# A Mamba layer beside a four-bit feed-forward layer on eight cores: x's scales and quotients moved ahead of the weights', and two input transfers swapped

## The chip, the cores and the metric

The kernel runs on the 8 cores of one Trainium2 chip. Each core takes two of the 16 sequences of x (512 tokens of 128 features) and a copy of all weights; the cores exchange nothing. The metric is the device time in microseconds of the slowest core; lower is better.

## The reference

With xn the layer-normed x, the output is x + mamba(xn) + ffn(xn), in float32. What matters of it:

```python
def fp4_quant_dequant(x):                     # blocks of 16 along the last dim
    scale = jnp.maximum(jnp.max(jnp.abs(xb), axis=-1, keepdims=True) / 6.0, 1e-12)
    q = _GRID[jnp.searchsorted(_MID, jnp.abs(xb / scale))] * jnp.sign(xb) * scale

def ffn(x):                                   # fp4_linear: both operands through fp4_quant_dequant
    return fp4_linear(silu(fp4_linear(x, w_gate)) * fp4_linear(x, w_up), w_down)

def mamba(x):
    x_in, z = split(x @ in_proj_w.T)
    x_in = silu(causal_conv(x_in, conv_w, taps=4) + conv_b)
    delta_in, Bp, Cp = split(x_in @ x_proj_w.T)
    delta = softplus(delta_in @ dt_proj_w.T + dt_proj_b)
    # for every token: h = exp(delta * A) * h + delta * Bp * x_in;  y = h . Cp + D * x_in
    return (y * silu(z)) @ out_proj_w.T
```

## The kernel before

Five engines work from queues written out by hand, and semaphores order them. The channels of the Mamba layer (256) are two halves of 128 partitions, its 16 states are worked through in steps of four for each half (8 steps, 32 scans), and the feed-forward layer is fitted into the gaps. The change is in the first 20 us, before the first scan.

**The transfers.** SyncE issues the loads one after another: x (L277), x_proj (L278), in_proj (L279), the convolution's taps (L280), the weights of the feed-forward layer (L283 to L286), and smaller ones. ScalarE's queue issues dt_proj. TensorE multiplies x_proj by dt_proj (L812, into deltaT), and turns in_proj (L789 on in_nat). The semaphore of x_proj's transfer, xp_in, is counted up and nobody waits for it: in_proj's, waited for before, is issued later.

**x.** VectorE norms x (L474 to L491) into xn. TensorE turns it, ScalarE moves it to xnT. The convolution is made in two ways at once. For channel half 1, TensorE makes in_proj's product into misc_ps[1] (L795), and VectorE does the taps: L515 for the first, and three times L520, which reads misc_ps (PSUM) and conv_x (SBUF). For half 0, ScalarE scales in_proj's weights by the taps (L372), TensorE turns them, ScalarE moves them to convT, and TensorE adds four products in misc_ps[0] (L795, "misc_ps<-xnT,convT", the tap products below). ScalarE then makes x_in from half 1 (L391, waits for VectorE's last L520) and from half 0 (L394, waits for the tap products). TensorE makes B's and C's rows from x_in (L843, one pair of matmuls for half 1, then one for half 0) and delta (L795, "y_ps<-x_in,deltaT"); from these come dt, u, the first dbx (L562) and the first scan (L573).

**The quantization.** One tile holds a scale's three stages: the largest absolute value of each block of 16 (L235), a sixth of it (L232), its reciprocal (L233), which is then multiplied by -(1 - 2^-22) (L234). VectorE makes these, for x (qx_scale, 32 blocks to a partition) and for the three weights together (ffn_scale, 70 blocks). GpSimd multiplies the values by the last (L236, the quotients), VectorE rounds them in three operations (L237, L240, L241), GpSimd multiplies by the scale (L243). The counts: qx_v and qw_v go up with every step of VectorE, qx_p and qw_p with GpSimd's.

**The order before.** VectorE reduces x (L235), waits for the feed-forward weights, makes all four steps of their scales, and then does the convolution, with one of x's three small steps in front of each L520:

```python
for k in range(1, TAPS):
    dve.wait_ge(qx_v, k)
    (small_scale, small_rcp, small_shrink)[k - 1](dve, qx_scale).then_inc(qx_v, 1)
    dve.wait_ge(conv_step, k)
    dve.scalar_tensor_tensor(out=conv_x[:, :, k:], ...).then_inc(conv_step, 1)
```

GpSimd's queue has the weights' quotients first, then x's. TensorE's queue is: dt_proj turned, one product to keep busy, in_proj turned, xn turned, three of four x_proj products, in_proj's product for VectorE, the taps turned, the fourth x_proj product, small columns, the tap products, then L843.

Of the kernel before, what the change touches and what calls it, by code (L numbers as in the profile page):

```python
# [21 lines left out]
P = 128  # L22
# [28 lines left out]
def mamba_ffn_program(nc, x, in_proj_w, conv_w, conv_b, x_proj_w, dt_proj_w, dt_proj_b, A_log, D,  # L51
# [11 lines left out]
    with ExitStack() as ctx:  # L63
# [19 lines left out]
        in_nat = sb("in_nat", [P, 4, P])  # L83
# [32 lines left out]
        qx_scale = sb("qx_scale", [P, 3, TOK // QBLK])  # L116
# [30 lines left out]
        in_in = sem("in_in")  # L147
        xp_in = sem("xp_in")
# [35 lines left out]
        qx_v = sem("qx_v")  # L184
        qx_p = sem("qx_p")
# [62 lines left out]
        X_ = (qx_scale, flat(xn[:, :, :]), qx[:, :], qx_step[:, :])  # L248
# [26 lines left out]
        @block.sync  # L275
        def _(sp):
            sp.dma_start(x_sb[:, :, :], x_t).then_inc(x_loaded, 16)  # L277
            sp.dma_start(xp_nat[:, :, :], x_proj_w[0:DI, :].rearrange("(c p) k -> p c k", p=P)).then_inc(xp_in, 16)  # L278
            sp.dma_start(in_nat[:, :, :], in_proj_w.rearrange("(c p) k -> p c k", p=P)).then_inc(in_in, 16)  # L279
            sp.dma_start(conv_col[:, :, :], conv_w.rearrange("(c p) o k -> p c (o k)", p=P)).then_inc(conv_in, 16)  # L280
            for m, w in enumerate((w_gate, w_up)):
                col = 3 * m * P
                sp.dma_start(ffn_nat[:, col:col + 2 * P].rearrange("p (c k) -> p c k", c=2),  # L283
                             w[0:2 * P, :].rearrange("(c p) k -> p c k", p=P)).then_inc(ffn_in, 16)
                sp.dma_start(ffn_nat[0:HID - 2 * P, col + 2 * P:col + 3 * P], w[2 * P:HID, :]).then_inc(ffn_in, 16)
            sp.dma_start(ffn_nat[:, 6 * P:WQ], w_down).then_inc(ffn_in, 16)  # L286
            sp.dma_start(xp_bc_nat[:, :], x_proj_w[DI:DI + 2 * STATES, :]).then_inc(small_in, 16)
            for i, src in enumerate((conv_b, dt_proj_b, D)):
                sp.dma_start(cols_nat[HALVES * i:HALVES * i + HALVES, :], src.rearrange("(c p) -> c p", p=P)).then_inc(small_in, 16)
            sp.dma_start(wo_nat[:, :], out_proj_w).then_inc(small_in, 16)  # L290
            sp.dma_start(A_col[:, :, :], A_log.rearrange("(c p) s -> p c s", p=P)).then_inc(a_in, 16)
            sp.wait_ge(c_sb_zeroed, 1)
            sp.dma_start(c_dram, c_diag[:, :, :]).then_inc(c_zeroed, 16)

            def spread(rows, s0, done):
                for p in range(PAIRS):
                    sp.dma_start(rows[:, 2 * p:2 * p + 2, :], bc_dram[s0 + 2 * p:s0 + 2 * p + 2, :].partition_broadcast(P)
                                 ).then_inc(done[p], 16)


            sp.wait_ge(moved["bc"], 1)
            sp.dma_start(bc_dram, bc_rows[:, :]).then_inc(bc_stored, 16)
            sp.wait_ge(bc_stored, 16)
            spread(b_rows[:, SG:2 * SG, :], SG, b_loaded[1])
            sp.wait_ge(c_zeroed, 16)
            for sg in range(NSG):
                s0 = STATES + SG * sg
                sp.dma_start(c_diagonal(sg), bc_rows[s0:s0 + SG, :].rearrange("s (k o) -> s k o", o=OFFS)
                             ).then_inc(c_stored, 16)

            spread(b_rows[:, 2 * SG:3 * SG, :], 2 * SG, b_loaded[2])
            sp.wait_ge(c_stored, 16 * NSG)
            sp.dma_start(c_diag[:, 0:1, :], c_dram[:, 0:1, :]).then_inc(c_loaded[0], 16)
            spread(b_rows[:, 3 * SG:4 * SG, :], 3 * SG, b_loaded[3])
            sp.dma_start(c_diag[:, 1:4, :], c_dram[:, 1:4, :]).then_inc(c_loaded[1], 16)
            spread(b_rows[:, 0:SG, :], 0, b_loaded[0])
            sp.wait_ge(dbx_done, PAIRS * NSG)
            spread(c_rows, 2 * STATES - SG, [c_rows_loaded] * PAIRS)

            for i in range(2):  # L320
                sp.wait_ge(out_done, i + 1)
                sp.dma_start(out_t[:, 2 * i:2 * i + 2, :], x_sb[:, 2 * i:2 * i + 2, :]).then_inc(out_stored, 16)
            sp.wait_ge(out_stored, 32)
# [146 lines left out]
        def _(dve):  # L470
# [31 lines left out]
                small_shrink(dve, sc).then_inc(s, 1)  # L502

            dve.wait_ge(ln_step, 16)
            largest(dve, *X_[0:2]).then_inc(qx_v, 1)
            dve.wait_ge(ffn_in, 16 * 5)
            dve.wait_ge(pad_zeroed, 2)
            scales(qw_v, ffn_scale, W_[1])
# [5 lines left out]
            x1 = seqs(misc_ps[1][:, :])  # L514
            dve.tensor_scalar(conv_x[:, :, :], x1, tap(TAPS - 1), None, ALU.mult).then_inc(conv_step, 1)  # L515
            for k in range(1, TAPS):
                dve.wait_ge(qx_v, k)
                (small_scale, small_rcp, small_shrink)[k - 1](dve, qx_scale).then_inc(qx_v, 1)
                dve.wait_ge(conv_step, k)
                dve.scalar_tensor_tensor(out=conv_x[:, :, k:], in0=x1[:, :, 0:SEQ - k], scalar=tap(TAPS - 1 - k),  # L520
                                         in1=conv_x[:, :, k:], op0=ALU.mult, op1=ALU.add).then_inc(conv_step, 1)
# [158 lines left out]
        @block.gpsimd  # L680
        def _(pool):
            pool.memset(ident[:, :], 0.0).then_inc(ident_ready, 1)
            pool.wait_ge(ident_ready, 1)
            pool.affine_select(out=ident[:, :], in_=ident[:, :], compare_op=ALU.not_equal, fill=1.0, base=0,  # L684
                               pattern=[[-1, P]], channel_multiplier=1).then_inc(ident_ready, 1)
            pool.memset(xnT[:, :, 0:PAD], 0.0).then_inc(pad_zeroed, 1)

            pool.wait_ge(pad_zeroed, 1)
            for m in range(2):
                last = pool.memset(ffn_nat[HID - 2 * P:P, (3 * m + 2) * P:(3 * m + 3) * P], 0.0)  # L690
            last.then_inc(pad_zeroed, 1)
            pool.wait_ge(pad_zeroed, 2)
            pool.memset(c_diag[:, :, :], 0.0).then_inc(c_sb_zeroed, 1)


            pool.wait_ge(qw_v, 4)
            by_rcp(pool, *W_[0:3]).then_inc(qw_p, 1)
            pool.wait_ge(qx_v, 4)
            by_rcp(pool, *X_[0:3]).then_inc(qx_p, 1)
            pool.wait_ge(qw_v, 7)  # L700
            by_scale(pool, ffn_scale[:, :, 0:3 * P // QBLK], W_gate[0]).then_inc(qw_p, 1)
            pool.wait_ge(qx_v, 7)
            by_scale(pool, X_[0], X_[2]).then_inc(qx_p, 1)
            pool.wait_ge(qw_v, 8)
            for c0, c1 in ((3 * P, 6 * P), (6 * P, WQ)):
                by_scale(pool, ffn_scale[:, :, c0 // QBLK:c1 // QBLK], ffn_q[:, c0:c1]).then_inc(qw_p, 1)

            def times_b(n):

                half, sg = n // NSG, n % NSG  # L710
                if n == 1 or n == NSG:
                    pool.wait_ge(u_done[half], 1)
                for p in range(PAIRS):
                    if n <= NSG:
                        pool.wait_ge(b_loaded[sg][p], 16)
                    if n >= 3:
                        pool.wait_ge(scan_done, SG * (n - 3) + 2 * (p + 1))
                    pool.tensor_tensor(dbx[n % 3][:, 2 * p:2 * p + 2, :], u[:, half, :].unsqueeze(1).broadcast_to([P, 2, TOK]),  # L718
                                       b_rows[:, SG * sg + 2 * p:SG * sg + 2 * p + 2, :], ALU.mult).then_inc(dbx_done, 1)

            for n in range(1, STEPS):
                times_b(n)
                if n == 1:
                    pool.wait_ge(dt_done, 2)
                    pool.tensor_tensor(u[:, 1, :], dt[:, 1, :], x_in[:, 1, :], ALU.mult).then_inc(u_done[1], 1)
                if n == 3:
                    pool.wait_ge(qh_v, 5)
                    pool.wait_ge(turned_down, 1)
                    by_rcp(pool, *H_[0:3]).then_inc(qh_p, 1)
                if n == 5:  # L730
                    pool.wait_ge(qh_v, 11)
                    by_scale(pool, H_[0], H_[2]).then_inc(qh_p, 1)
            pool.wait_ge(moved["z"], 2)
            pool.wait_ge(c_rows_loaded, 16 * PAIRS)
            pool.tensor_tensor(c_rows[:, 2:4, :], c_rows[:, 2:4, :], silu_z[:, 1, :].unsqueeze(1).broadcast_to([P, 2, TOK]),
                               ALU.mult).then_inc(c_gated, 1)
            pool.wait_ge(multiplied, 2)
            pool.tensor_tensor(prod[:, 0, :], prod[:, 0, :], prod[:, 1, :], ALU.add).then_inc(added_p, 1)
# [3 lines left out]
        def _(pe):  # L742
# [74 lines left out]
                last = pe.transpose(turn_ps[0][:, t * P:t * P + P], xn[:, t, :], ident[:, :])  # L817
            last.then_inc(made["xnT"], 1)
            pe.wait_ge(moved_dtw, 1)
            for kb, c in ((0, 0), (0, 1), (1, 0)):  # L820
                delta_weights(kb, c)

# [176 lines left out]
```

## Time and profile before

| | us |
|---|---|
| median of 3 runs | 88.09 (87.54 to 88.56) |
| the profiled execution, its own time | 88.25 |
| span of its slowest core (core 0) | 86.5 |
| spans of all cores | 83.8 to 86.5 |
| busy on core 0: TensorE, VectorE | 72.4, 72.6 |
| busy on core 0: ScalarE, GpSimd | 57.6, 53.9 |

The page is that of the slowest core; the trace holds all eight. A line of a timeline gives the start and the length in us, the engine, the line of the kernel, the operation, the tile written and those read, partitions x elements, and how many instructions are merged in it; in brackets stands how long the engine had been idle before it and what ended the idle time. Times count from the start of the core's span. A float32 matmul of the program is more than one instruction in the trace. Two instructions of an engine may overlap by some hundredths where one drains.

### The profile page before, as it was taken

How to read it: one execution, taken by the hardware profiler on the slowest of the kernel's cores; microseconds unless marked ns; L12 is line 12 of the kernel's file. 1: busy time of each engine (PE TensorE's matmuls, PEld its weight loads, DVE VectorE, ACT ScalarE, POOL GpSimd, SP SyncE). 2: the span in 40 equal slices, each digit the busy share in tenths (PEclk: the TensorE clock that was granted, in tenths of full speed). 3: DMA queues.
4: the chain of work that ended last, by engine and by line, in shares of the span. 5: the costliest groups of instructions: out<-in, count | busy, mean ns of one | idle time of the engine just before them, and what ended most of it. 6: DMA issues, size and time to landing. Idle time of an engine off the chain costs nothing.

```text
span 86.5 us, 1546 instructions; the slowest of 8 cores (83.8 to 86.5 us)
## 1 busy us (share of the span) xinstructions
PE 72.4 (84%) x587; PEld 49.2 (57%) x587; DVE 72.6 (84%) x105; ACT 57.6 (67%) x103; POOL 53.9 (62%) x35
## 2 busy tenths in 40 slices
PE   2993999729999899986299999499579999899970
PEld 2360855114333545674279585284469989797960
DVE  0068189999944999999999989999998999999950
ACT  5012779165539999998786979485569999876000
POOL 5700007240993699893398899997299999945000
PEclk9999999996599999999965999999999999999999
DMA  0978940000118789734995000085000000000004
GB/s 18 293 196 217 408 168 8 0 0 0 30 49 226 224 186 272 173 121 176 392 401 226 9 8 0 0 250 235 0 8 0 0 0 0 8 0 0 0 0 121
DMA packets 6258, 9.56 MB, mean 111 GB/s; under 512 B 1510, under 2 KB 4556, under 8 KB 6124
## 3 DMA queue, kind: packets, MB, share of 16 engines
q1 hardware_dynamic: 5980, 9.22, 33.2%
q10 hardware_dynamic: 272, 0.26, 0.9%
q8 instruction: 4, 0.07, 0.4%
q14 instruction: 2, 0.02, 0.1%
HBM read 8.07 MB, written 1.41 MB: 110 GB/s over the span
## 4 chain that ended last, share of the span: by engine, by line
PE 39%; DVE 28%; ACT 11%; issue 8%; DMA 7%; SPq 4%; ACTq 0%; DVEq 0%
DVE hs L573 11%; PE misc_ps L795 7%; PE turn_ps L754 7%; DMA fp_values<-in_L_ffn_w_down 7%; ACT hT L352 5%; PE y_ps L777 4%; ACT dA_ps L345 4%; PE y_ps L795 3%; PE turn_ps L795 3%; PE y_ps L843 3%; PE misc_ps L903 2%; DVE conv_x L520 2%; DVE dbx L562 2%; DVE fp_quotients L241 2%; PE misc_ps L783 2%
## 5 line engine op out<-in xcount | busy, mean ns | idle before, releaser
L718 POOL TENSOR_TENSOR dbx<-u,b_rows 128x1024 f32<-128x1024 f32 x14 | 33.0, 2388 | 5.1 <-DMA b_rows<-bc_rows_dram 5.1
L573 DVE TENSOR_TENSOR_SCAN hs<-dA_ps,dbx 128x512 f32<-128x512 f32 x30 | 35.2, 1208 | 0.5 <-ACT dA_ps L345 0.3
L345 ACT ACTIVATE dA_ps<-dt,A_col 128x510 f32<-128x510 f32 x30 | 20.7, 703 | 5.9 <-DVE hs L573 5.9
L754 PE MATMUL turn_ps<-ident,hs 128*128 128x128 f32 x112 | 16.8, 296 | 5.8 <-DVE hs L573 5.4
L754 PEld LDWEIGHTS turn_ps<-ident,hs 128*128 128x128 f32 x112 | 14.4, 197 | 8.8 <-DVE hs L573 6.9
L352 ACT COPY hT<-turn_ps 128x512 f32<-128x512 f32 x28 | 15.3, 600 | 1.6 <-PE turn_ps L754 1.3
L236 POOL TENSOR_TENSOR fp_quotients<-fp_values,ffn_scale 128x1120 f32<-128x1120 f32 x1 | 2.1, 2095 | 9.8 <-DVE ffn_scale L234 9.8
L777 PE MATMUL y_ps<-hT,c_diag 128*32 128x128 f32 x224 | 8.2, 294 | 0.0
L777 PEld LDWEIGHTS y_ps<-hT,c_diag 128*32 128x32 f32 x224 | 6.5, 145 | 0.8 <-issue 0.2
L243 POOL TENSOR_TENSOR fp_quotients<-fp_quotients,ffn_scale 128x384 f32<-128x384 f32 (+1 forms) x3 | 3.3, 1096 | 3.3 <-DVE fp_quotients L241 3.3
L801 PE MATMUL misc_ps<-ident 128*128 128x512 f32 x4 | 3.8, 1101 | 1.5 <-POOL ident L684 1.5
L474 DVE BATCH_NORM_STATS2 stats<-x_sb 128x6 f32<-128x128 f32 x4 | 0.9, 282 | 4.8 <-DMA x_sb<-in_L_attn_x 4.8
L843 PE MATMUL y_ps<-x_in,bcT 128*128 128x512 f32 x4 | 2.6, 780 | 2.1 <-ACT x_in L391 2.1
L243 POOL TENSOR_TENSOR fp_quotients<-fp_quotients,qh_scale 128x1408 f32<-128x1408 f32 x1 | 2.6, 2593 | 2.3 <-DVE fp_quotients L241 2.3
L783 PE MATMUL y_ps<-ident 128*128 128x512 f32 x8 | 3.8, 593 | 0.0
L795 PE MATMUL misc_ps<-xnT,convT 128*128 128x512 f32 x8 | 3.7, 604 | 0.0
L795 PE MATMUL misc_ps<-xnT,inT 128*128 128x512 f32 x6 | 3.1, 626 | 0.3 <-DVE dbx L562 0.3
L783 PE MATMUL misc_ps<-ident 128*128 128x512 f32 x6 | 3.2, 636 | 0.0
L236 POOL TENSOR_TENSOR fp_quotients<-fp_values,qh_scale 128x1408 f32<-128x1408 f32 x1 | 2.6, 2597 | 0.8 <-DVE hs L573 0.8
L235 DVE TENSOR_REDUCE ffn_scale<-fp_values 128x70 f32<-128x1120 f32 x1 | 1.3, 1321 | 2.0 <-DMA fp_values<-in_L_ffn_w_down 2.0
L898 PE MATMUL misc_ps<-downT,hqT 128*128 128x128 f32 (+1 forms) x24 | 3.0, 274 | 0.0
L795 PE MATMUL y_ps<-x_in,deltaT 128*128 128x512 f32 x4 | 3.0, 892 | 0.0
(149 smaller groups left out, 133.2 us busy)
## 6 DMA issues: line engine op xcount, KB each, us to landing
b_rows<-bc_rows_dram SPq DMA_DIRECT2D x10, 512.0 KB, 7.1
c_diag_dram<-c_diag SPq DMA_DIRECT2D x1, 1024.0 KB, 6.5
c_diag<-c_diag_dram SPq DMA_DIRECT2D x1, 768.0 KB, 13.5
x_sb<-in_L_attn_x SPq DMA_DIRECT2D x1, 256.0 KB, 4.1
dtw_nat<-in_L_attn_dt_proj_w ACTq DMA_DIRECT2D x1, 256.0 KB, 3.9
xp_nat<-in_L_attn_x_proj_w SPq DMA_DIRECT2D x1, 256.0 KB, 5.1
in_nat<-in_L_attn_in_proj_w SPq DMA_DIRECT2D x1, 256.0 KB, 6.9
c_diag<-c_diag_dram SPq DMA_DIRECT2D x1, 256.0 KB, 5.8
```

The source lines that it names most:

```text
L236: by_rcp = lambda eng, sc, src, q: eng.tensor_tensor(blk(q), blk(src), wide(sc, 2), ALU.mult)
L243: by_scale = lambda eng, sc, q: eng.tensor_tensor(blk(q), blk(q), wide(sc, 1), ALU.mult)
L345: act.activation(cols(dA_bank(m)[:, :]), cols(dt[:, half, :]), ACT.Exp, scale=A_col[:, half, s:s + 1]).then_inc(exp_done, 1)
L352: act.copy(hT[:, n % 2, 4 * q:4 * q + 4, :].rearrange("p o d -> p (o d)"), turn_ps[q % 2][:, :]).then_inc(hT_moved, 1)
L573: dve.tensor_tensor_scan(out=hs[n % 3][:, TOK * j:TOK * j + TOK], data0=dA_bank(m)[:, :], data1=dbx[n % 3][:, j, :], initial=0.0, op0=ALU. ...
L718: pool.tensor_tensor(dbx[n % 3][:, 2 * p:2 * p + 2, :], u[:, half, :].unsqueeze(1).broadcast_to([P, 2, TOK]), b_rows[:, SG * sg + 2 * p:SG ...
L754: last = pe.transpose(turn_ps[q % 2][:, o * P:o * P + P], cols[:, 4 * q + o, :], ident[:, :])
L777: last = pe.matmul(y, lhsT=by_off(c_diag[:, sg, :])[:, off, :], rhs=hT[:, n % 2, off, :], start=False, stop=(n in (NSG - 1, STEPS - 2) and ...
L783: last = pe.matmul(bank_in[:, :], lhsT=ident[:, :], rhs=ident[:, :].unsqueeze(1).broadcast_to([P, TILES, P]), start=True, stop=True)
L795: last = pe.matmul(ps, lhsT=l, rhs=r, start=(k == 0), stop=(k == len(lhs) - 1))
L801: pe.matmul(misc_ps[0][:, :], lhsT=ident[:, :], rhs=ident[:, :].unsqueeze(1).broadcast_to([P, TILES, P]), start=True, stop=True)
L843: last = pe.matmul(y_ps[0][:, :], lhsT=bcT[:, k, :, :].rearrange("p r m -> p (r m)"), rhs=x_in[:, k, :], start=(i == 0), stop=(i == 1))
```

## The change

x_proj's and in_proj's loads change places in SyncE's queue, and TensorE now waits for x_proj's. VectorE makes all four steps of x's scales ahead of its wait for the weights, and the convolution stands alone. GpSimd takes x's quotients ahead of the weights'. Nothing else is changed, and every engine makes the same operations as before.

```diff
             sp.dma_start(x_sb[:, :, :], x_t).then_inc(x_loaded, 16)
+            sp.dma_start(in_nat[:, :, :], in_proj_w.rearrange("(c p) k -> p c k", p=P)).then_inc(in_in, 16)
             sp.dma_start(xp_nat[:, :, :], x_proj_w[0:DI, :].rearrange("(c p) k -> p c k", p=P)).then_inc(xp_in, 16)
-            sp.dma_start(in_nat[:, :, :], in_proj_w.rearrange("(c p) k -> p c k", p=P)).then_inc(in_in, 16)
...
             dve.wait_ge(ln_step, 16)
-            largest(dve, *X_[0:2]).then_inc(qx_v, 1)
+            scales(qx_v, X_[0], X_[1])
             dve.wait_ge(ffn_in, 16 * 5)
             dve.wait_ge(pad_zeroed, 2)
             scales(qw_v, ffn_scale, W_[1])
...
             for k in range(1, TAPS):
-                dve.wait_ge(qx_v, k)
-                (small_scale, small_rcp, small_shrink)[k - 1](dve, qx_scale).then_inc(qx_v, 1)
                 dve.wait_ge(conv_step, k)
...
+            pool.wait_ge(qx_v, 4)
+            by_rcp(pool, *X_[0:3]).then_inc(qx_p, 1)
             pool.wait_ge(qw_v, 4)
             by_rcp(pool, *W_[0:3]).then_inc(qw_p, 1)
-            pool.wait_ge(qx_v, 4)
-            by_rcp(pool, *X_[0:3]).then_inc(qx_p, 1)
...
             pe.wait_ge(moved_dtw, 1)
+            pe.wait_ge(xp_in, 16)
             for kb, c in ((0, 0), (0, 1), (1, 0)):
                 delta_weights(kb, c)
```

## Rows read from the trace of the kernel before

**Rows 1.** The cores: span from first to last instruction, mean granted clock.

```profile
core 0: 86.5 us, clock 0.961
core 1: 84.7 us, clock 0.980
...
core 5: 84.6 us, clock 1.000
```

**Rows 2.** The chain of waits of core 0: start, length, what.

```profile
14.16 1.56 DVE qx_scale L232
```

**Rows 3.** The timeline of core 0, VectorE, from 11 to 56 us.

```profile
11.09 1.32 DVE L235 TENSOR_REDUCE ffn_scale<-fp_values 128x70 f32<-128x1120 f32 x1 [2.03 <-DMA fp_values<-in_L_ffn_w_down]
...
16.29 0.34 DVE L233 RECIPROCAL qx_scale<-qx_scale 128x32 f32<-128x32 f32 x1
...
17.11 0.17 DVE L234 TENSOR_SCALAR qx_scale<-qx_scale 128x32 f32<-128x32 f32 x1
17.23 0.74 DVE L520 SCALAR_TENSOR_TENSOR conv_x<-misc_ps,conv_col,conv_x 128x506 f32<-128x506 f32 x1
...
22.18 1.56 DVE L241 SCALAR_TENSOR_TENSOR fp_quotients<-fp_steps,fp_quotients 128x736 f32<-128x736 f32 x1
...
30.24 1.22 DVE L573 TENSOR_TENSOR_SCAN hs<-dA_ps,dbx 128x512 f32<-128x512 f32 x1
...
55.50 0.86 DVE L241 SCALAR_TENSOR_TENSOR fp_quotients<-misc_ps,fp_quotients 128x704 f32<-128x704 f32 x1
```

**Rows 4.** The timeline of core 0, GpSimd, from 13 to 60 us.

```profile
13.59 2.10 POOL L236 TENSOR_TENSOR fp_quotients<-fp_values,ffn_scale 128x1120 f32<-128x1120 f32 x1 [9.79 <-DVE ffn_scale L234]
17.36 1.06 POOL L236 TENSOR_TENSOR qx<-xn,qx_scale 128x512 f32<-128x512 f32 x1 [1.68 <-DVE qx_scale L234]
...
50.48 9.44 POOL L718 TENSOR_TENSOR dbx<-u,b_rows 128x1024 f32<-128x1024 f32 x4
```

**Rows 5.** The timeline of core 0, TensorE, from 13 to 22 us.

```profile
13.12 3.70 PE L795 MATMUL misc_ps<-xnT,convT 128*128 128x512 f32 x8
18.94 2.59 PE L843 MATMUL y_ps<-x_in,bcT 128*128 128x512 f32 x4 [2.12 <-ACT x_in L391]
```

**Rows 6.** One stretch of core 0: length, busy by engine, granted clock, DMA.

```profile
20.00:21.00 1.00, 1.00 (x3) 0.40 (x2) 1.00 (x2) 0.67 (x1) 0.00 (x0) 0.56 0.00 0
```

**Rows 7.** The timeline of core 3, TensorE.

```profile
18.35 1.96 PE L843 MATMUL y_ps<-x_in,bcT 128*128 128x512 f32 x4 [1.86 <-ACT x_in L391]
```

**Rows 8.** The timelines of core 1: TensorE, and VectorE's first scan.

```profile
10.94 1.47 PE L812 MATMUL dA_ps<-dtwT,xp_nat 128*128 128x256 f32 x6
...
14.39 3.70 PE L795 MATMUL misc_ps<-xnT,convT 128*128 128x512 f32 x8
18.96 1.96 PE L843 MATMUL y_ps<-x_in,bcT 128*128 128x512 f32 x4 [0.88 <-ACT x_in L391]
...
28.57 1.21 DVE L573 TENSOR_TENSOR_SCAN hs<-dA_ps,dbx 128x512 f32<-128x512 f32 x1
```

**Rows 9.** The timelines of core 5: VectorE's first instruction, TensorE, the first scan.

```profile
7.21 0.87 DVE L474 BATCH_NORM_STATS2 stats<-x_sb 128x6 f32<-128x128 f32 x4 [7.21 <-DMA x_sb<-in_L_attn_x]
...
9.65 0.85 PE L789 MATMUL y_ps<-ident,in_nat 128*128 128x128 f32 x3
11.15 2.36 PE L812 MATMUL dA_ps<-dtwT,xp_nat 128*128 128x256 f32 x6
...
15.48 3.70 PE L795 MATMUL misc_ps<-xnT,convT 128*128 128x512 f32 x8
19.20 1.96 PE L843 MATMUL y_ps<-x_in,bcT 128*128 128x512 f32 x4
...
28.81 1.21 DVE L573 TENSOR_TENSOR_SCAN hs<-dA_ps,dbx 128x512 f32<-128x512 f32 x1
```

**Rows 10.** DMA issues of core 0: engine, count, KB, us to landing.

```profile
xp_nat<-in_L_attn_x_proj_w SPq DMA_DIRECT2D x1, 256.0 KB, 5.1
in_nat<-in_L_attn_in_proj_w SPq DMA_DIRECT2D x1, 256.0 KB, 6.9
```

## The prediction

> **What bounds the kernel now.** I read the list of cores first [rows 1]: the slowest core, core 0, ends at 86.5 us, core 1 at 84.7, core 5 at 84.6. The time of this execution is 88.25 us, so 1.75 us lie around the slowest span; the runs shown have a median of 88.09, which is 0.16 less. I work out spans and then add 1.75 - 0.16 = 1.59.
>
> The chain of waits of core 0 comes second [rows 2]. It is to be read for a small thing in a bad place: between VectorE's first and second step of the half of the convolution that it makes stands the second step of x's scales, L232, with 1.56 us for 128x32 values. The like operation L234 on the same tile takes 0.17 [rows 3]. The timeline of GpSimd says what it waited for: the quotients of the weights run from 13.59 for 2.10, to 15.69, and L232 ends at 15.72 [rows 4]. So VectorE stands behind GpSimd for the part of SBUF's access that the two share, and the chain from L520 by ScalarE's SiLU to TensorE's L843 stands with it.
>
> Third comes TensorE on core 0 [rows 5]: the tap products end at 13.12 + 3.70 = 16.82, and L843 begins at 18.94, after 2.12 us of waiting for x_in. The stretches show what follows: the granted clock is 0.56 from 20 to 21 us, that is the lower of its two levels, 1.2 of 2.4 GHz, for part of it [rows 6]. L843 takes 2.59 there; on core 3, with a wait of 1.86, it takes 1.96 [rows 7].
>
> Fourth come the cores where x itself lands late. On core 1 the tap products end at 14.39 + 3.70 = 18.09 and L843 starts at 18.96, after 0.88 [rows 8]. On core 5 they end at 15.48 + 3.70 = 19.18 and L843 starts at 19.20 with no wait [rows 9]: there VectorE is no bound at all. From L843's start to the first scan (L573) it is 28.57 - 18.96 = 9.61 on core 1, 28.81 - 19.20 = 9.61 on core 5, and 30.24 - 18.94 = 11.30 on core 0 [rows 3, 5, 8, 9]. The 1.69 between them is the price of the lower clock on core 0. From the first scan to the end it is 56.3, 56.1 and 55.8 us on cores 0, 1 and 5: whatever the first scan wins, the end wins, to within some 0.3.
>
> **The change, part by part.** *Scales of x at once.* On core 0 VectorE idles 2.03 us for the last weights before its reduction at 11.09 [rows 3]. Three small steps go in there: 0.17 + 0.34 + 0.17 and three hand-overs, some 0.8 us, all hidden. Where x lands late that cover is gone (on core 5 x arrives at 7.21 [rows 9]), and the same 0.8 then stands ahead of the weights' reduction. Off the path go the 1.56 of L232 and, in the chain, what L233 and L234 took between the steps; but L520 must then wait for its own predecessor, so I take 1.6 of a possible 1.56 to 1.9. VectorE's last L520 on core 0 ends near 17.97 - 1.6 = 16.4. On late cores the net is 1.6 - 0.8 = 0.8.
>
> Do the L520s now meet the weights' quotients in the stall's stead? They run from 14.2 to 16.4, beside GpSimd's 13.59 to 15.69. Two rows disagree at first sight. L241 with 736 columns and both inputs in SBUF took 1.56 beside GpSimd. L241 with one input in PSUM (misc_ps) took 0.86 for 704 columns while GpSimd worked without a break [rows 3, 4]. L520 reads misc_ps and conv_x, so it is like the second; and its last one, from 17.23, ran its 0.74 beside the quotients of x from 17.36, which took 1.06 [rows 3, 4]. I take no stall; the other end, a wait to 15.69, gives back the whole 1.6 and is a rival.
>
> The Trainium skill, page "SBUF — State Buffer", section "Who interferes with whom", draws the same line: a VectorE instruction with at most one SBUF input and outside the two-port modes does not contend, one with two SBUF inputs does. By it the gain of 1.6 stands; were one SBUF input enough, it would be zero. The PSUM rows agree with the first, which is why that rival gets a small chance.
>
> *Quotients of x first on GpSimd.* Its queue holds the weights' quotients behind the new wait. On core 0 x's quotients (1.06) can run near 9.9 to 11, before the weights' scales exist. On late cores they start with the weights' reduction, and 1.06 is less than its 1.32 [rows 3, 4], so the weights' L232 finds GpSimd free again by 0.2 us. If it did not, the weights' scales would be up to 1.06 late; on core 5 VectorE has more than that in hand before 19.18. Cost taken: nothing. VectorE's four-bit steps follow the convolution and move forward with it, so u and the first dbx are not later than now.
>
> *in_proj's transfer ahead of x_proj's.* They are issued at 1.22 and 1.77 and land after 5.1 and 6.9 us on core 0, at 6.3 and 8.7 [rows 10]. Swapped, in_proj should land near 6.3 to 7 and x_proj near 8.7. What in_proj gains is hidden: on core 5 TensorE turns it at 9.65 straight from its queue with no wait [rows 9], and on core 0 the tap products are not what ends last. I take 0; up to about 1 us on core 0's tap products, which changes nothing of the slowest core. The new wait for xp_in stands in TensorE's queue ahead of the x_proj products, and behind it are the product for VectorE, the taps and all after. Those x_proj products start at 10.94 on core 1 and 11.15 on core 5 [rows 8, 9], over 2 us after 8.7; on core 0 they come after x's turning, at about the time of the landing. Cost 0; past the start it would be one for one.
>
> **The sum.** Core 0: L843 can start 1.6 earlier, at 17.35, after the tap products' 16.82, so TensorE waits 0.5 in place of 2.12 and I take it that the clock stays up: gain 1.6 + 1.69 = 3.3, end at 83.2. Core 1: L843 starts at 18.09 at the earliest, gain 0.87, end at 83.8; the first pair of its four matmuls lasts 0.98 (half of 1.96), and ScalarE, which waits for the same tap products, must make the other half in that time. Core 5: L843 starts with the end of its tap products as before, gain 0, end at 84.6. None of the other cores of each kind ends later than these. So the slowest core is one that x reaches late, with 84.6: **84.6 + 1.59 = 86.2 us**, against 88.1. Most of what core 0 wins is not seen in the time: a core that does not win takes its place.
>
> **The rivals.**
> *A late core without core 5's slow products.* Its six x_proj matmuls took 2.36, core 1's 1.47 [rows 8, 9]. In an execution where no late core has that, the slowest is core 1 with 83.8: 85.4 us. For it: one core of eight showed it. Against: one in eight is enough.
> *The stall moves into L520.* Core 0 keeps its 17.97, its wait and its low clock: 88.1 us, no change. For it: L241's 1.56. Against: the two PSUM rows.
> *The low clock was not the rule.* If the kernel before, beside which the change is timed, mostly runs without it, its slowest core is core 1 with 84.7, or 86.3 us, and 86.2 after is no difference. For it: core 3 kept its clock after 1.86 us of waiting. Against: the runs shown, 87.54 to 88.56, all lie above 86.3.
> *x_proj lands too late (slower).* TensorE stands at the new wait. On core 5 this costs one for one from 11.15 on; about 1.9 us later, at 13.05, core 5 is where core 0 was, and a wait of that length is also what cost core 0 its clock, 1.69 more: 84.6 + 1.9 + 1.7 = 88.2, or 89.8 us. For it: nothing bounds the landing but the rows of now. Against: x_proj's transfer would need 11.3 us from its issue, where the one in that place takes 6.9.
>
> **How the numbers follow.** Forecast 0.55, at 86.2 (its own range 85.5 to 86.9); late cores without slow products 0.17, at 85.4; low clock not the rule 0.13, also at 86.2 but without a difference; stall moved 0.10, at 88.1; x_proj late 0.05, at 89.8. Faster by over 1% (about what a measurement of this kernel can tell from no change): 0.55 + 0.17 = 0.72. Within 1%: 0.13 + 0.10 = 0.23. Slower: 0.05. The range goes down to 85.0, that is 85.4 less most of the half microsecond by which the runs shown scatter, and up to 87.6: a core like core 1 that loses its clock (83.8 + 1.7, or 87.1 us) and the same scatter. What is left out is the stall moved, x_proj late, and little else.
>
> **What would show it.** Right: L232 on qx_scale takes about 0.17 and lies before the weights' reduction on core 0; L520 keeps about 0.74 beside GpSimd's quotients; L843 follows the tap products within 0.6 us on every core; L843 takes 1.96 on every core; the slowest core is one with a late x. Wrong: L520s that end when GpSimd's quotients end; L843 still at 2.59 somewhere; a wait of TensorE on x_proj's transfer ahead of L812; or a core with an early x that still ends last.

## The result, and the profile after

The changed kernel takes 87.00 us in the median of 16 executions (85.67 to 89.57), the kernel before 87.98 beside it (87.14 to 89.39). The ratio is 0.984 [0.980, 0.988]: faster by 1.6%. The ratio leaves out executions in which the cores of a die show a lower clock, or which take over 1.5% longer than the fastest of their kernel; the profiled one is among them (cores 6 and 7 at 0.946), so only its cores 0 to 5 are read below. Over the executions that it uses the changed kernel's median is 86.11, to which the ratio puts 86.11 / 0.9842 = 87.5 before.

The profiled execution took 87.03 us, with 85.2 on its slowest core, so 1.83 lie around the span. Its list of cores:

```profile
core 0: 83.4 us, clock 0.980
core 1: 85.2 us, clock 0.960
...
core 3: 84.1 us, clock 0.980
...
core 6: 85.0 us, clock 0.946
```

Core 0, the slowest before with 86.5 [rows 1], is 3.1 us shorter. The slowest is now core 1, where x lands at 8.12 us. Lines have moved up a little: L520 is now L518, L573 L571, L795 L793, L812 L810 and L843 L842. The chain of waits of the changed kernel, on core 1:

```profile
0.75 7.35 DMA x_sb<-in_L_attn_x
...
12.38 0.19 DVE qx_scale L232
...
16.18 0.76 DVE conv_x L518
...
18.58 0.73 ACT x_in L391
19.45 1.96 PE y_ps L842 x4
```

The 1.56 of L232 [rows 2] is 0.19 (0.18 in the timeline). The chain still goes over VectorE, but it now begins with x's transfer and passes through x's own scales. The timeline of core 1 after, VectorE, GpSimd and TensorE:

```profile
8.12 0.88 DVE L474 BATCH_NORM_STATS2 stats<-x_sb 128x6 f32<-128x128 f32 x4 [8.12 <-DMA x_sb<-in_L_attn_x]
...
11.66 0.69 DVE L235 TENSOR_REDUCE qx_scale<-xn 128x32 f32<-128x512 f32 x1
12.38 0.18 DVE L232 TENSOR_SCALAR qx_scale<-qx_scale 128x32 f32<-128x32 f32 x1
...
13.08 1.31 DVE L235 TENSOR_REDUCE ffn_scale<-fp_values 128x70 f32<-128x1120 f32 x1
...
15.39 0.75 DVE L515 TENSOR_SCALAR conv_x<-misc_ps,conv_col 128x512 f32<-128x512 f32 x1
16.18 2.31 DVE L518 SCALAR_TENSOR_TENSOR conv_x<-misc_ps,conv_col,conv_x 128x510 f32<-128x510 f32 x3
...
13.25 1.06 POOL L236 TENSOR_TENSOR qx<-xn,qx_scale 128x512 f32<-128x512 f32 x1 [9.47 <-DVE qx_scale L234]
15.56 2.10 POOL L236 TENSOR_TENSOR fp_quotients<-fp_values,ffn_scale 128x1120 f32<-128x1120 f32 x1 [1.25 <-DVE ffn_scale L234]
...
15.29 3.70 PE L793 MATMUL misc_ps<-xnT,convT 128*128 128x512 f32 x8
19.45 1.96 PE L842 MATMUL y_ps<-x_in,bcT 128*128 128x512 f32 x4 [0.46 <-ACT x_in L391]
...
29.05 1.21 DVE L571 TENSOR_TENSOR_SCAN hs<-dA_ps,dbx 128x512 f32<-128x512 f32 x1
```

Three L518s take 2.31 in a row, from 16.18 to 18.49, beside GpSimd's quotients (15.56 to 17.66), so none waits. The tap products end at 15.29 + 3.70 = 18.99, and L842 begins 0.46 later, behind x_in: VectorE still ends last, but by less. L842 to the first scan is 29.05 - 19.45 = 9.60, as before [rows 8]. On core 0, TensorE and VectorE after:

```profile
9.57 1.53 PE L810 MATMUL dA_ps<-dtwT,xp_nat 128*128 128x256 f32 x6 [0.46 <-DMA xp_nat<-in_L_attn_x_proj_w]
...
17.65 1.96 PE L842 MATMUL y_ps<-x_in,bcT 128*128 128x512 f32 x4 [0.64 <-ACT x_in L391]
...
11.28 1.32 DVE L235 TENSOR_REDUCE ffn_scale<-fp_values 128x70 f32<-128x1120 f32 x1 [1.01 <-DMA fp_values<-in_L_ffn_w_down]
```

The wait of 2.12 ahead of L842 is 0.64, and its 2.59 [rows 5] is 1.96: the clock stayed up. The reduction's idle time of 2.03 [rows 3] has shrunk to 1.01: 0.8 of the difference is x's small steps (9.48 to 10.26); the rest is that x landed 0.38 later in this execution (5.22, before 4.84) and the weights only 0.19. And TensorE waits 0.46 for x_proj.

### The profile page after: what moved, and what is told of

It reads as the page before. It is cut to its first block, busy times and chain, and to the rows that moved or that the text cites. A ratio compares the mean times of both kernels' runs of the same rounds, so it can differ in the third digit from the quotient of the medians.

```text
span 85.2 us, 1547 instructions; the slowest of 8 cores (82.2 to 85.2 us)
## 1 busy us (share of the span) xinstructions
PE 71.4 (84%) x587; PEld 48.6 (57%) x587; DVE 71.2 (84%) x105; ACT 57.6 (68%) x103; POOL 54.1 (63%) x35
## 4 chain that ended last, share of the span: by engine, by line
PE 37%; DVE 31%; ACT 11%; DMA 9%; issue 8%; ACTq 0%; DVEq 0%
DVE hs L571 11%; DMA x_sb<-in_L_attn_x 9%; PE misc_ps L793 7%; PE turn_ps L752 7%; ACT hT L352 5%; PE y_ps L775 4%; ACT dA_ps L345 4%; PE turn_ps L793 3%; DVE conv_x L518 3%; PE misc_ps L902 2%; PE y_ps L842 2%; DVE dbx L560 2%; DVE fp_quotients L241 2%; PE misc_ps L781 2%; PE y_ps L793 2%
## 5 line engine op out<-in xcount | busy, mean ns | idle before, releaser
L571 DVE TENSOR_TENSOR_SCAN hs<-dA_ps,dbx 128x512 f32<-128x512 f32 x30 | 35.2, 1208 | 0.5 <-ACT dA_ps L345 0.3
L236 POOL TENSOR_TENSOR qx<-xn,qx_scale 128x512 f32<-128x512 f32 x1 | 1.1, 1058 | 9.5 <-DVE qx_scale L234 9.5
L243 POOL TENSOR_TENSOR fp_quotients<-fp_quotients,ffn_scale 128x384 f32<-128x384 f32 (+1 forms) x3 | 4.1, 1374 | 4.2 <-DVE fp_quotients L241 4.2
L793 PE MATMUL misc_ps<-xnT,convT 128*128 128x512 f32 x8 | 3.7, 604 | 0.0
L787 PE MATMUL turn_ps<-ident,dtw_nat 128*128 128x128 f32 x4 | 1.0, 386 | 2.9 <-DMA dtw_nat<-in_L_attn_dt_proj_w 2.9
L793 PE MATMUL misc_ps<-xnT,inT 128*128 128x512 f32 x6 | 3.0, 609 | 0.3 <-DVE dbx L560 0.3
L787 PEld LDWEIGHTS turn_ps<-ident,dtw_nat 128*128 128x128 f32 x4 | 0.6, 174 | 4.2 <-DMA dtw_nat<-in_L_attn_dt_proj_w 4.2
```

Source lines behind the costliest of these rows:

```text
L236: by_rcp = lambda eng, sc, src, q: eng.tensor_tensor(blk(q), blk(src), wide(sc, 2), ALU.mult)
L243: by_scale = lambda eng, sc, q: eng.tensor_tensor(blk(q), blk(q), wide(sc, 1), ALU.mult)
L571: dve.tensor_tensor_scan(out=hs[n % 3][:, TOK * j:TOK * j + TOK], data0=dA_bank(m)[:, :], data1=dbx[n % 3][:, j, :], initial=0.0, op0=ALU. ...
L793: last = pe.matmul(ps, lhsT=l, rhs=r, start=(k == 0), stop=(k == len(lhs) - 1))
```

## The experiments

All are read by ratio to the kernel before beside them. The first four ran together (before: 87.45), the next four (87.62), then two (87.28) and two (87.39). "Late cores" are those that x reaches after 6 us; the time from landing to the end is the core's span less that landing. The diffs are shortened, and lines in them that are not code name the operations.

**e1_order_only: the change without its transfers.** The changed kernel with x_proj ahead of in_proj again, and without the new wait.

```diff
-sp.dma_start(in_nat...)   # ahead of xp_nat
+sp.dma_start(in_nat...)   # behind xp_nat
-            pe.wait_ge(xp_in, 16)
```

> The changed kernel with the two transfers in the old order and without the new wait; VectorE's and GpSimd's new order stays. Theory (all of the gain is GpSimd no longer holding VectorE's small step): ratio to the kernel before 0.984, as the whole change, within 0.005; L843 waits about 0.5 us for x_in on every core and takes 1.96. Rival (in_proj's earlier landing carries part of the gain): ratio 0.99 or more.

86.17 us, 0.989 [0.983, 0.995]. On its late cores it is 77.1 us from x's landing to the end, and 11.32 or 11.33 to L841, which is the changed kernel's L842 (77.1 and 11.33 there on cores 1 and 3). Core 5:

```profile
6.92 0.88 DVE L474 BATCH_NORM_STATS2 stats<-x_sb 128x6 f32<-128x128 f32 x4 [6.92 <-DMA x_sb<-in_L_attn_x]
...
18.25 1.96 PE L841 MATMUL y_ps<-x_in,bcT 128*128 128x512 f32 x4 [0.45 <-ACT x_in L391]
```

The order of the scales makes most or all of the gain; the interval holds both the ratio expected and the rival's 0.99. The wait of 0.5 ahead of L841 that was expected on every core is missed: it is 0.07 to 0.94.

**e2_transfers_only: the transfers without the order.** The kernel before, with in_proj first and the wait for x_proj.

```diff
+            sp.dma_start(in_nat...)   # ahead of xp_nat
...
             pe.wait_ge(moved_dtw, 1)
+            pe.wait_ge(xp_in, 16)
```

> The kernel before with the two transfers swapped and the new wait of TensorE, nothing else. Theory: ratio 1.000 within 0.004; L232 on qx_scale still takes about 1.6 us, in_proj lands 1 to 2 us earlier and nothing uses it. Rival: ratio 0.995 or less. If the new wait costs, 1.005 or more.

87.46 us, 1.002 [0.997, 1.006]: nothing. Its TensorE timelines show something on the clock that I had not looked for. Core 0, then core 4:

```profile
18.39 3.45 PE L844 MATMUL y_ps<-x_in,bcT 128*128 128x512 f32 x4 [2.04 <-ACT x_in L391]
...
18.45 1.96 PE L844 MATMUL y_ps<-x_in,bcT 128*128 128x512 f32 x4 [2.21 <-ACT x_in L391]
```

After 2.04 us of waiting the four matmuls take 3.45; after 2.21, on another core, 1.96. The length of this wait alone does not say whether the clock falls.

**e3_gpsimd_waits: the stall taken away from the other side.** The kernel before, with GpSimd's quotients of the weights held back until x's scales are made.

```diff
+            pool.wait_ge(qx_v, 4)
             pool.wait_ge(qw_v, 4)
             by_rcp(pool, *W_[0:3]).then_inc(qw_p, 1)
```

> The kernel before with one wait more: GpSimd starts the weights' quotients only when all small steps of x's scales are done. VectorE's instructions and their order are those of before. Theory (L232 stands behind GpSimd's quotients): L232 takes about 0.2 in place of 1.6, the weights' quotients start some 2.5 us later, VectorE's last L520 ends about 1.5 earlier, and the ratio is 0.98 to 0.99 although GpSimd works later. Rival (L232 is slow by itself, or for what stands ahead of it on VectorE): it still takes about 1.6, and the ratio is 1.00 to 1.01.

88.73 us, 1.010 [1.001, 1.019]: slower. Core 0, VectorE, GpSimd and TensorE:

```profile
12.78 0.75 DVE L515 TENSOR_SCALAR conv_x<-misc_ps,conv_col 128x512 f32<-128x512 f32 x1
13.44 0.17 DVE L232 TENSOR_SCALAR qx_scale<-qx_scale 128x32 f32<-128x32 f32 x1
...
15.17 0.74 DVE L520 SCALAR_TENSOR_TENSOR conv_x<-misc_ps,conv_col,conv_x 128x506 f32<-128x506 f32 x1
17.44 1.58 DVE L237 TENSOR_SCALAR fp_steps<-fp_quotients 128x1120 int32<-128x1120 int32 x1 [1.52 <-POOL fp_quotients L236]
...
28.31 1.21 DVE L573 TENSOR_TENSOR_SCAN hs<-dA_ps,dbx 128x512 f32<-128x512 f32 x1
...
15.31 2.10 POOL L236 TENSOR_TENSOR fp_quotients<-fp_values,ffn_scale 128x1120 f32<-128x1120 f32 x1 [11.53 <-DVE qx_scale L234]
...
16.88 1.95 PE L844 MATMUL y_ps<-x_in,bcT 128*128 128x512 f32 x4 [0.27 <-ACT x_in L391]
27.18 3.78 PE L796 MATMUL misc_ps<-xnT,inT 128*128 128x512 f32 x4 [1.80 <-DVE dbx L562]
```

With GpSimd idle, L232 takes 0.17, so its 1.56 was GpSimd's doing: that cause is shown. L844 starts 2 us earlier than L843 did [rows 5]. But the weights' quotients run from 15.31 to 17.41 and VectorE's next queued step, L237, waits 1.52 for them, so that u and dbx are late: from L844 to the first scan it is 28.31 - 16.88 = 11.43, in place of 9.61, and TensorE then waits 1.80 for dbx. The same wait has moved behind L844. That alone gives the gain back. What makes e3 slower goes with the clock: behind waits of 1.52 to 1.81 for dbx the four L796 matmuls of this line take 2.93 to 3.78 on six cores, and from the first scan to the end these take 57.1 to 58.6 us; on cores 2 and 6 the matmuls keep 1.98 and 1.99, and the rest takes 55.9 and 55.6. Core 2:

```profile
27.42 1.98 PE L796 MATMUL misc_ps<-xnT,inT 128*128 128x512 f32 x4 [1.81 <-DVE dbx L562]
```

The order of GpSimd's queue is free only where x's scales are made early as well.

**e4_gap_filled: the low clock taken away by itself.** The kernel before, with one product without use to keep TensorE busy while it waits for x_in.

```diff
+            keep_warm(y_ps[1], 1)
             pe.wait_ge(moved_bcT, 1)
```

> The kernel before with one more product of the unit matrix (512 columns, 0.9 to 1 us, into a bank that is free) between the tap products and L843. The stall of VectorE stays. Theory (a good half of core 0's loss was the clock, lost in the 2 us of TensorE's wait): L843 takes 1.96 on every core, cores that lost their clock there win 1.7, cores with a late x lose 0.1 at most, and the ratio is 0.985 to 0.995. Rival (the clock falls there for another reason, or so rarely that it does not set the time): ratio 1.00 to 1.01, or L843 still at 2.5 somewhere.

87.18 us, 0.999 [0.995, 1.003]. L844 takes 1.96 on seven cores (1.88 on core 4), so none shows the lower clock there, and the time is the same. Core 5, TensorE:

```profile
17.87 1.02 PE L783 MATMUL y_ps<-ident 128*128 128x512 f32 x2
19.15 1.96 PE L844 MATMUL y_ps<-x_in,bcT 128*128 128x512 f32 x4 [0.26 <-ACT x_in L391]
```

The slowest cores here end at 85.3 and 85.0. So core 0's 86.5 [rows 1] is gone and the median is not. The mean clocks of all executions say more. In the profiles of the kernel before and of e2, the three cores whose L843 or L844 is slow (2.59, 3.05 and 3.45) have 0.960 or 0.961, the other 13 have 0.98 or more. Of the executions that the ratio uses, the last core has 0.961 or less in 7 of 16 of the kernel before (median 87.46; the other nine 86.76), and in 1 of 9 of e4, whose other eight take 87.03. So the executions with the low clock take some 0.7 more, less than the 1.69 that I counted for core 0, as the next core is close behind it; and the added product seems to cost about 0.3 elsewhere (from x's landing to the end e4's late cores take 77.6 to 78.5, those of e2 77.4 to 78.1). The mean does not say where the clock was low: core 1 of the changed kernel has its 0.960 with 0.50 to 0.70 between 8 and 12 us, ahead of L842.

**e5_changed_again and e6_scales_in_psum: the same stall avoided by where a tile lies.** e5 is the changed kernel. e6 is the kernel before in its old order, with e2's transfers, but with x's largest values and reciprocals in PSUM, so that each small step has one side there.

```diff
+            qx_max, qx_rcp = turn_ps[1][:, 0:32], turn_ps[1][:, 32:64]
+            dve.wait_ge(moved_dtw, 1)
+            dve.tensor_reduce(qx_max, ...)
...
-                (small_scale, small_rcp, small_shrink)[k - 1](dve, qx_scale)
+                # k = 1: qx_scale[1] <- qx_max;  k = 2: qx_rcp <- 1 / qx_scale[1];  k = 3: qx_scale[2] <- qx_rcp
```

> The changed kernel itself, beside the three others of this group. Ratio to the kernel before 0.984 to 0.99; on every core L842 starts 11.3 us after x's landing where x lands after 6.4 us.

> The kernel before with the two transfers swapped; VectorE's and GpSimd's order is the old one, x's small steps between the steps of the convolution, but the largest values of x and their reciprocals lie in PSUM, so that none of the three small steps has both its sides in SBUF. Theory (VectorE and GpSimd share a part of SBUF's access, and the small step waits for that alone): L232's place takes about 0.2 us beside GpSimd's quotients, the last L520 ends 3.1 us after L515's start, and since x's scales no longer stand ahead of the weights', cores with a late x start L843 with the tap products, about 10.9 us after x's landing, 0.4 earlier than in the changed kernel: ratio 0.98 to 0.985. Rival (the step waits for GpSimd for another reason, or x's later quotients give the gain back at L237): L232's place still takes 1.6, or the ratio is 0.995 or more.

e5: 85.89 us, 0.987 [0.982, 0.992]. e6: 85.49 us, 0.983 [0.978, 0.988]. Core 5 of e6, VectorE, GpSimd and TensorE:

```profile
7.01 0.87 DVE L474 BATCH_NORM_STATS2 stats<-x_sb 128x6 f32<-128x128 f32 x4 [7.01 <-DMA x_sb<-in_L_attn_x]
...
14.13 0.18 DVE L521 TENSOR_SCALAR qx_scale<-turn_ps 128x32 f32<-128x32 f32 x1
...
13.64 2.10 POOL L236 TENSOR_TENSOR fp_quotients<-fp_values,ffn_scale 128x1120 f32<-128x1120 f32 x1 [9.86 <-DVE ffn_scale L234]
...
14.25 3.70 PE L802 MATMUL misc_ps<-xnT,convT 128*128 128x512 f32 x8
17.79 2.07 PE L851 MATMUL y_ps<-x_in,bcT 128*128 128x512 f32 x4
```

The step of 32 columns takes 0.18 in the middle of GpSimd's 2.10. The old place between the convolution's steps costs nothing once the stall is gone, and L851 follows the tap products with no wait, 17.79 - 7.01 = 10.78 after x, where the changed kernel needs 11.33. Of that half microsecond the time shows no more than a hint: the two intervals overlap, and from x's landing to the end the late cores of e6 take 76.4 to 77.0 us, those of e5 76.7 to 77.1.

**e7_x_on_two_queues and e8_psum_and_two_queues: x itself earlier.** The changed kernel (e8: e6) with x's transfer in two halves, the second from ScalarE's queue ahead of dt_proj.

```diff
-            sp.dma_start(x_sb[:, :, :], x_t)
+            sp.dma_start(x_sb[:, 0:2, :], x_t[:, 0:2, :])
...
+            act.dma_start(x_sb[:, 2:4, :], x_t[:, 2:4, :])    # ahead of dtw_nat
```

> The changed kernel with x's transfer in two halves, one on SyncE's queue and one on ScalarE's, where it goes ahead of dt_proj's. Theory (what now sets the slowest core is the landing of x): x lands 0.5 to 2 us earlier on cores where it was late, dt_proj's later, and the slowest core's end moves with x's landing: ratio 0.965 to 0.98. Rival (x lands late for the traffic of all cores, not for dt_proj beside it; or dt_proj's turning is next): x's landing or L842's start do not move, ratio 0.984 to 0.99.

> Both of the two before together. Theory: the gains add, as one shortens what comes before x's landing and the other what comes after: ratio 0.96 to 0.975. Rival: the weights of the feed-forward layer land next, and nothing is left of one of the two: the ratio of the better one alone.

87.29 us, 1.004 [0.999, 1.008], and 87.50 us, 1.003 [0.997, 1.009]: a miss, all the gain is gone. Among the DMA issues of core 7 of e7, with the us to landing last, x is early:

```profile
dtw_nat<-in_L_attn_dt_proj_w ACTq DMA_DIRECT2D x1, 256.0 KB, 7.0
...
x_sb<-in_L_attn_x SPq DMA_DIRECT2D x1, 128.0 KB, 2.5
x_sb<-in_L_attn_x ACTq DMA_DIRECT2D x1, 128.0 KB, 3.0
```

And TensorE's timeline there says who is late next:

```profile
8.29 1.12 PE L788 MATMUL turn_ps<-ident,dtw_nat 128*128 128x128 f32 x4 [2.99 <-DMA dtw_nat<-in_L_attn_dt_proj_w]
...
11.54 1.06 PE L816 MATMUL turn_ps<-ident,xn 128*128 128x128 f32 x4
...
16.61 3.70 PE L794 MATMUL misc_ps<-xnT,convT 128*128 128x512 f32 x8
20.15 2.06 PE L843 MATMUL y_ps<-x_in,bcT 128*128 128x512 f32 x4
```

x was there at 3.77, but TensorE's queue has dt_proj's turning first, which stood 2.99 us for a transfer that had gone behind x's half; all else queued up behind it, and the tap products end at 20.31. The time of landing that was won for x was lost in a queue written for a late x.

**e9_x_first_everywhere, e10_queues_only, e11_x_first_again, e12_changed_beside: the queue turned round.** e9 and e11 are e7 with x first in the queues of TensorE and ScalarE too; e10 has only these queues, with x in one transfer; e12 is the changed kernel.

```diff
 # TensorE's queue, e9 to e11
-dt_proj turned, keep_warm x1, in_proj turned, xn turned, three x_proj products, in_proj's product
+keep_warm x2, xn turned, in_proj turned, dt_proj turned, in_proj's product, three x_proj products
 # ScalarE's copies
-dtwT, inT, two tap scalings, xnT, two tap scalings
+xnT, inT, dtwT, four tap scalings
```

> The changed kernel with x's transfer on two queues ahead of dt_proj's, as in the run before, and with TensorE's and ScalarE's queues in the order in which things then land: xn turned, in_proj turned, dt_proj turned, in_proj's product, x_proj's products. Theory (with x early, TensorE's queue behind dt_proj's landing was what set the start of L843): the tap products end near 16.5 us on every core, L843 starts at 17 to 17.7 with VectorE's convolution, which the feed-forward weights' landing then sets, and the ratio is 0.965 to 0.98. Rival (TensorE works the early part at the lower clock, or DMA traffic holds in_proj and the taps): the tap products end after 17.5, ratio 0.985 or more.

> The changed kernel with the new order of TensorE's and ScalarE's queues alone; x stays on one queue beside dt_proj. Theory (x's landing sets the cores where it is late, and dt_proj lands with it): L842 still starts about 11.3 us after x's landing there, ratio 0.984 to 0.99. Rival (the order alone carries the gain): ratio as in the run beside it.

> x on two queues with TensorE's and ScalarE's queues in the order of landing, beside the changed kernel on the same chip, as the two ratios so far (0.980 and 0.984 to 0.987, of different chips) leave open which is faster. Theory: its ratio to the kernel before is 0.004 to 0.01 below that of the changed kernel. Rival: the same within 0.003.

> The changed kernel beside the one before on the same chip: ratio to the kernel before 0.984 to 0.99.

e9: 85.13 us, 0.980 [0.975, 0.985]. e11: 84.96 us, 0.975 [0.970, 0.979], and e12 beside it 85.87 us, 0.984 [0.979, 0.989]. e10: 88.62 us, 1.003 [0.997, 1.009]; this ratio rests on 4 of its 13 executions, and over all of them the median is 1.5% above the 87.28 beside it. L841 starts 12.1 to 13.5 us after x's landing on its late cores, where 11.3 was expected. In e10 TensorE stands on xn instead, on core 1:

```profile
10.44 1.10 PE L810 MATMUL turn_ps<-ident,xn 128*128 128x128 f32 x4 [3.35 <-DVE xn L490]
```

Its stretches (length, busy by engine, granted clock, DMA) then show the lower clock, 1.2 of 2.4 GHz:

```profile
13.00:14.00 1.00, 1.00 (x2) 0.48 (x2) 0.96 (x2) 1.00 (x5) 0.84 (x1) 0.50 0.00 0
```

With both together no core is late. TensorE on core 4 of e11, its slowest:

```profile
12.59 3.70 PE L793 MATMUL misc_ps<-xnT,convT 128*128 128x512 f32 x8
17.28 1.96 PE L842 MATMUL y_ps<-x_in,bcT 128*128 128x512 f32 x4 [0.99 <-ACT x_in L391]
```

And from the list of cores of e11, its slowest and its fastest:

```profile
core 4: 83.0 us, clock 0.979
core 5: 82.2 us, clock 0.996
```

e12's cores reach from 82.4 to 83.8. In e11 x lands at 3.63 to 4.49 us, in e12 at 4.83 to 7.05. So an early x and queues written for it, together, take away most of the difference between cores and are worth about 0.9 us more (84.96 against 85.87; the intervals of the two just meet at 0.979, but five of e11's six executions, at 84.56 to 85.11, lie below all twelve of e12, which start at 85.27; the sixth took 90.4). Neither the transfer in two queues (e7) nor the turned queues (e10) is worth anything alone.

## Why the prediction was right or wrong

The time came out inside the range and on the side forecast: 86.2 was forecast, 87.00 measured over all executions, 86.11 over those that the ratio uses. The ratio was forecast as 86.2 / 88.09 = 0.979 and is 0.984. That 86.2 lies so near 86.11 is in part luck: its 84.6 stood for core 5's slow products, and what makes a core the last is another thing (below). The steps use these rows of the kernel before, VectorE on core 0, then on core 1:

```profile
13.41 0.74 DVE L515 TENSOR_SCALAR conv_x<-misc_ps,conv_col 128x512 f32<-128x512 f32 x1
...
6.99 0.87 DVE L474 BATCH_NORM_STATS2 stats<-x_sb 128x6 f32<-128x128 f32 x4 [6.99 <-DMA x_sb<-in_L_attn_x]
...
10.53 0.69 DVE L235 TENSOR_REDUCE qx_scale<-xn 128x32 f32<-128x512 f32 x1
11.13 1.31 DVE L235 TENSOR_REDUCE ffn_scale<-fp_values 128x70 f32<-128x1120 f32 x1
```

By steps:

- **The stall goes and does not move into L520: right.** e3 shows its cause, 0.17 with GpSimd held back. L518 runs at 2.31 for three beside the quotients. The Trainium skill, page "VectorE: DVE Perf Modes", section "Why PSUM operands drop a tier", adds that an operand in PSUM excludes the mode that needs both of SBUF's read ports; e6 agrees on the stalled instruction itself, 0.18 with one side in PSUM.
- **The term of 1.6, "of a possible 1.56 to 1.9": too large by a little.** I let the small steps' own time count towards it. Before, L515's start to the last L520's end was 17.97 - 13.41 = 4.56 on core 0, and after, on core 1, 18.49 - 15.39 = 3.10. With the small steps still in between but no stall (e3) it was 15.91 - 12.78 = 3.13: they lay in gaps in which each L520 waits for the one before. What was to be won was the stall alone, some 1.46.
- **0.8 for x's scales where x lands late: right.** On core 1, from the start of x's reduction to that of the weights' was 0.60 us before (10.53 to 11.13) and is 1.42 (11.66 to 13.08): 0.82.
- **Core 1's gain of 0.87: this step failed.** I let L843 start with the tap products' end, that is, I took VectorE's half for done by then. It is not: L518 ends at 18.49, ScalarE's SiLU follows, and L842 starts at 19.45, 0.96 later. By the trace of before (L520's end at 17.97, L843 at 18.94 on core 0) that way could have been added: core 1's gain is the net of the two terms above, 1.46 - 0.82 = 0.64. Measured from x's landing (6.99, then 8.12) to L843 or L842 (18.96, then 19.45): 11.97 before, 11.33 after, 0.64. Core 5, for which I had 0, wins as much, 11.99 before and 11.32 after. The sign that I gave, L842 within 0.6 of the tap products, holds on core 1 with 0.46 and is missed by a little on cores 0, 2 and 4, with 0.64 to 0.74.
- **The slowest core is one with a late x: right, for another reason.** I had core 5 at 84.6 because of six x_proj matmuls of 2.36. In the profile after no late core has them (1.47 on each of cores 1, 3 and 5); core 5 ends at 83.9, 76.87 after x's 7.03. Core 1 ends last because x landed there at 8.12, later than on any core before, and 8.12 + 77.08 = 85.2. So the rival without slow products had its condition right, and its price of 83.8 for a late core nearly fits where x lands at about 7 us (cores 3 and 5 here, 84.1 and 83.9; core 3 of e12, 83.8), though it rested on the 0.87 that failed. I treated the time of landing as fixed; in this profile it decides which of cores 0 to 5 ends last, and in e11, without late landings, the cores lie within 0.8.
- **Core 0 wins 3.3: 3.1 in the profile (86.5 to 83.4), with x 0.38 later.** From x's landing to the first scan it wins 3.36 (30.24 - 4.84 = 25.40 before, 27.26 - 5.22 = 22.04 after), so both of its terms are there. In the time they count only where a core loses its clock. Of the 56 executions of the kernel before beside the four groups of experiments that the ratios use, the last core has a mean clock of 0.961 or less in 24 (median 87.45); the other 32 have a median of 86.77. Of those of the changed kernel (e1, e5, e12) it is 3 of 26, and the other 23 have 85.85. The rival "the low clock was not the rule" is thus right about 32 of the 56 (of all 86 executions, longer ones included, about the same 32), and its 86.3 is what the fastest of them takes (86.29). But it expected no difference there, and some 0.9 is left (86.77 to 85.85). To this belongs the 0.64 that the late cores win, where I gave core 5 nothing; which core came last in each execution, and why, the traces do not show.
- **The transfers count for nothing: right within the errors.** e2 is 1.002, and e1 without them 0.989, where the changed kernel has 0.984 to 0.987 in its own groups; whether a few tenths of a per cent are theirs stays open. The new wait was named as a sign of being wrong: it is there, 0.46 on core 0 ahead of L810, and costs nothing, since on that core VectorE's half ends last.
- **GpSimd's order costs nothing: right, by 0.11.** On core 1 x's quotients end at 13.25 + 1.06 = 14.31, and the weights' L232, which would have stood behind them, starts at 14.42.

Not settled: why x lands at 5 us on some cores and at 7 to 8 on others. e7 brings it to 3.5 to 4.6 everywhere, but changes two things at once: x in two queues, and dt_proj behind it.

## What to carry to other kernels

A small VectorE step with both sides in SBUF can wait for the end of the GpSimd instruction beside it (1.56 us here, where its twin takes 0.17): look in the timeline for one that takes many times its twin, and move it ahead, or put one side into PSUM. A stall that is taken away has to be followed to the next consumer in every queue (e3 moved it behind L844, e7 into TensorE's queue) before a gain is counted. With several cores, forecast the slowest one from when its inputs land, since the core that was slowest in one profile need not be it in the next.

## What the runs showed of the hardware

The clock did not follow the length of a wait: 2.04 us ahead of four matmuls lost it (3.45 in place of 1.96) and 2.21 did not, in the same execution (e2); in e3 1.52 lost it on one core and 1.81 did not on another. And one load of 256 KB, issued at the same place of the same program, landed at 4.8 us on one core and at 8.1 on another, in one execution of the changed kernel.
